# Moving the small products between projection groups, and the reciprocal ahead of the peaks, in a fused Perceiver block

## The chip, the cores and the metric

The kernel runs on 1 core of one Trainium2 chip. The metric is the device time of one execution in microseconds (us); three runs of the kernel before gave 2118.65 us as their median (2117.56 to 2120.82). TensorE (PE) multiplies matrices into PSUM, an accumulator of 8 banks of 512 float32 columns; VectorE (DVE), ScalarE (ACT) and GpSimd (POOL) work elementwise; SyncE (SP) issues the loads. Each engine runs its own list of instructions in order, and semaphores tie the lists together.

## The reference

Two layers, each cross-attention, self-mixing and a feed-forward part, on x of 2 x 256 tokens with 256 channels. The change touches only the two cross-attentions to a context of 2 x 4096 rows: the first has 8 heads and an output bias, the second 16 heads and a bias on the scores.

```python
q = (x @ Wq).reshape(B, N, HEADS, DIM_HEAD)              # first layer
k = (context @ Wk).reshape(B, M, HEADS, DIM_HEAD)
v = (context @ Wv).reshape(B, M, HEADS, DIM_HEAD)
sim = jnp.einsum('bihd,bjhd->bhij', q, k) * SCALE
attn = jax.nn.softmax(sim, axis=-1)
out = jnp.einsum('bhij,bjhd->bihd', attn, v).reshape(B, N, INNER)
return out @ Wo + bo
...
scores = jnp.einsum('bhqd,bhkd->bhqk', q, k) * D_MODEL ** (-0.5) + attn_bias    # second layer
weights = jax.nn.softmax(scores, axis=-1)
out = jnp.einsum('bhqk,bhkd->bhqd', weights, v)
...
x = x + _L0_xattn_ref(_layernorm(x, axis=-1), ctx_1024, ...)
x = x + _L0_attn_ref(_layernorm(x, axis=-1), ...)
x = x + _L0_ffn_ref(_layernorm(x, axis=-1), ...)
x = x + _L1_xattn_ref(_layernorm(x, axis=-1), ctx_1024, ctx_1024, fside_1x1xSxS2_0, ...)
x = x + _L1_attn_ref(_layernorm(x, axis=-1), ...)
x = x + _L1_ffn_ref(_layernorm(x, axis=-1), ...)
```

## The kernel before

`build` runs six stages. Stages 0 and 3 are `cross_attention`, called "plain" (8 heads, so 8 steps) and "biased" (16 heads, 16 steps). A step is one pair of heads of one batch. The order of all work in a stage is written out by hand in `sweep` functions, one per engine, that are called once per round. Round `m` attends step `m` (exponentials, sums, weighing of the values), scores step `m + 1` (products of queries and keys, their maxima), and projects values for `m + 1` and keys for `m + 2`.

- **TensorE** goes over 8 groups `g`: `weigh(m, g)` (L381), two `scores` (L369), and between them pieces of the projections. A piece is 512 context rows of values (`("V", g)`, L329) or keys (`("K", g)`, L320). All pieces of a round go to one bank, `PIECE`, and each waits (`pe.wait_ge(piece_kept, ...)`, L338) until ScalarE has copied the piece before it. At the end of a round stand V6, V7, K5, K6 and K7, and with them five small things: `spread_sums` (the sums of the exponentials, added over partitions and spread, L392), `turn_peaks` (transposes of the maxima, L404), `spread_peaks` (L409), `queries` (L347) and `project` (the output projection, L417).
- **VectorE** evicts the scores with the bias in the biased stage (`scores_out`, L573), keeps the running maximum (`peak`, L587, two per 256 rows), and subtracts the peak (`lower`, L594) 4 steps ahead of their use (`AHEAD`). At the end of a round: `find_peaks` (L603, needs the turned maxima), `place_peaks` (a diagonal, L608, which `spread_peaks` needs), `shares` (the reciprocal of the sums, L599), `output` (heads times shares, L615, which `project` needs), four `lower` and `add` (L620).
- **ScalarE** copies pieces (`piece_out`, L497 and L508) and queries (`queries_out`, L513), evicts the scores in the plain stage (L519), and takes the exponentials (L524). GpSimd adds them up (L298).
- **SyncE** loads each step's weights when their last reader is done, and in one round of each stage (`SWITCH`) the context of the second batch, in four chunks behind V1, V3, V5 and V7.

The stage has one first round that only scores, then regular rounds (6 plain, 14 biased, one of each being `SWITCH`), a next to last one without keys, and a last one that only attends.

Of the kernel before, what the change touches and what calls it, by code (L numbers as in the profile page):

```python
# [160 lines left out]
def cross_attention(nc, c, k, tag, wqkv, w_out, b_out, ctx_t, biased, heads, scale):  # L161
# [11 lines left out]
    NP = 2 * NG  # L173
# [4 lines left out]
    with ExitStack() as stack:  # L178
# [76 lines left out]
        with nc.Block() as block:  # L255
# [57 lines left out]
            def _(pe):  # L313
# [20 lines left out]
                def piece(m, which):  # L334
                    if which not in pieces_of(m):
                        return
                    kind, g = which
                    pe.wait_ge(piece_kept, piece_count(m, which) - 1)  # L338
                    if kind == "V":
                        values(m + 1, g)  # L340
                    else:
                        keys(m + 2, g, PIECE)

                def queries(p):
                    pe.wait_ge(*loaded(p, wq_in))
                    for i in range(DC):
                        last = pe.matmul(c.ps[:, QUERIES, 0:S], W[:, 0, i, :], c.XNT[:, i, bass.ds(row(p) * S, S)],  # L347
                                         start=(i == 0), stop=(i == DC - 1))
                    last.then_inc(q_done, 1)
# [72 lines left out]
                def sweep(m, attending, scoring, more_keys):  # L422
                    for g in range(NG):
                        if attending:
                            weigh(m, g)
                        if not scoring:
                            for kp in (2 * g, 2 * g + 1):
                                if kp >= LAST_SUMS:
                                    add_up(m, kp)
                        if scoring:  # L430
                            if g in BEFORE_SCORES:
                                piece(m, BEFORE_SCORES[g])
                            scores(m + 1, 2 * g)
                            scores(m + 1, 2 * g + 1)
                            piece(m, AFTER_SCORES[g])
                    if attending:
                        spread_sums(m, scoring)
                    if scoring:
                        piece(m, ("V", 6))
                        turn_peaks(m + 1)  # L440
                        piece(m, ("V", 7))
                        spread_peaks(m + 1)
                    if more_keys:
                        piece(m, ("K", 5))
                        queries(m + 2)
                        piece(m, ("K", 6))
                    if attending:
                        project(m)
                    if more_keys:
                        piece(m, ("K", 7))  # L450

                def first_keys(g):
# [40 lines left out]
            @block.scalar  # L493
            def _(act):
                def keys_out(count, g, bank):
                    act.wait_ge(piece_done, count)
                    act.activation(KT[:, g * KG:(g + 1) * KG], c.ps[:, bank, :], ACT.Copy).then_inc(piece_kept, 1)  # L497

                def piece_out(m, which):
                    if which not in pieces_of(m):  # L500
                        return
                    kind, g = which
                    count = piece_count(m, which)
                    if kind == "K":
                        keys_out(count, g, PIECE)
                    else:
                        act.wait_ge(piece_done, count)
                        act.activation(VS[:, 4 * g:4 * g + 4, :].rearrange("p a n -> p (a n)"), c.ps[:, PIECE, :],  # L508
                                       ACT.Copy).then_inc(piece_kept, 1)

                def queries_out(p):
                    act.wait_ge(q_done, p + 1)
                    act.activation(QS[:, :], c.ps[:, QUERIES, 0:S], ACT.Copy, scale=scale).then_inc(q_kept, 1)  # L513

                def scores_out(p, kp, attending):
                    act.wait_ge(scores_done, NP * p + kp + 1)
                    if attending:
                        act.wait_ge(summed, NP * (p - 1) + max(kp, 1))
                    act.activation(both(E[:, kp, :, :, :]), scores_bank(kp), ACT.Copy).then_inc(scores_kept, 1)  # L519

                def exponential(p, kp):
                    act.wait_ge(lowered, NP * p + kp + 1)
                    at = both(E[:, kp, :, :, :])
                    act.activation(at, at, ACT.Exp).then_inc(exp_done, 1)  # L524

                def sweep(m, attending, scoring, more_keys):
                    for g in range(NG):
                        if scoring:
                            if g in BEFORE_SCORES:
                                piece_out(m, BEFORE_SCORES[g])  # L530
                            if not biased:
                                scores_out(m + 1, 2 * g, attending)
                                scores_out(m + 1, 2 * g + 1, attending)
                            piece_out(m, AFTER_SCORES[g])
                        if attending and 2 * g + AHEAD < NP:
                            exponential(m, 2 * g + AHEAD)
                            exponential(m, 2 * g + AHEAD + 1)
                    if scoring:
                        piece_out(m, ("V", 6))
                        piece_out(m, ("V", 7))  # L540
                        piece_out(m, ("K", 5))
                        if more_keys:
                            queries_out(m + 2)
                        piece_out(m, ("K", 6))
                        exponential(m + 1, 0)
                        exponential(m + 1, 1)
                        piece_out(m, ("K", 7))
                        exponential(m + 1, 2)
                        exponential(m + 1, 3)

                if b_out is not None:
                    act.dma_start(bo[:, :], b_out.rearrange("(o n) -> o n", o=1)).then_inc(rest_in, 16)
                norm_scalar(c, act, k)

                act.wait_ge(c.ln_std, k + 1)
                keys_out(NP * START + 1, 0, PIECE)
                keys_out(NP * START + 2, 1, PIECE + 1)
                queries_out(START)
                for g in range(2, NG):
                    keys_out(NP * START + g + 1, g, PIECE + g % 4)  # L560
                sweep(START - 1, False, True, True)
                with act.Fori(START, END - 2) as m:
                    sweep(m, True, True, True)
                sweep(END - 2, True, True, False)
                sweep(END - 1, True, False, False)

            @block.vector
            def _(dve):
# [28 lines left out]
                def shares(m):  # L597
                    dve.wait_ge(sums_spread, m + 1)
                    dve.reciprocal(SHARE[:, :], c.ps[:, SUMS_SPREAD, :]).then_inc(shares_done, 1)  # L599
# [21 lines left out]

                def sweep(m, attending, scoring):
                    for kp in range(NP):
                        if biased and attending and kp + AHEAD < NP:
                            lower(m, kp + AHEAD)
                        if scoring and kp > 0:
                            peak(m + 1, kp - 1, 0)
                        if scoring and biased:
                            scores_out(m + 1, kp, attending)
                            if kp > 0:  # L630
                                peak(m + 1, kp - 1, 1)
                        if not biased and attending and kp + AHEAD < NP:
                            lower(m, kp + AHEAD)
                        if scoring and not biased and kp > 0:
                            peak(m + 1, kp - 1, 1)
                    if scoring:
                        peak(m + 1, NP - 1, 0)
                        peak(m + 1, NP - 1, 1)
                    if scoring:
                        find_peaks(m + 1)  # L640
                        place_peaks(m + 1)
                    if attending:
                        shares(m)
                        output(m)
                    if scoring:
                        for kp in range(AHEAD):
                            lower(m + 1, kp)
                    if attending:
                        add(m)
# [1435 lines left out]
```

## Time and profile before

| | |
|---|---|
| median of 3 runs | 2118.65 us (2117.56 to 2120.82) |
| the profiled execution | 2118.65 us, its span 2116.9 us |
| PE busy | 1921.9 us, 91% |
| PE weight load busy | 1317.8 us, 62% |
| DVE busy | 1637.3 us, 77% |
| ACT busy | 830.5 us, 39% |
| POOL busy | 928.8 us, 44% |
| mean granted TensorE clock | 0.947 |

The span is from the first to the last instruction. The plain stage ends near 570 us and the biased one runs from about 900 to 1980 us. Busy shares are means over stages with different limits, so the argument looks at single rounds. A busy TensorE holds modelled ends of pipelined matmuls; starts are the safer thing to read. In the timeline a row gives start, length, engine, line and operation, what is written and read, and how many instructions are merged; in brackets stands the idle time before it and what ended that.

### The profile page before, as it was taken

What the parts mean: (1) busy time and instruction counts of PE and PEld (TensorE: products, weight loads), DVE (VectorE), ACT (ScalarE), POOL (GpSimd) and SP (SyncE); (2) the same over time, 40 slices, a digit from 0 to 9 for tenths busy, and PEclk for the clock granted to TensorE, in tenths of its full rate; (3) what the DMA queues carried; (4) which work ended last, traced back from release to release, by engine and by line L of the source; (5) the groups of instructions that cost most, each with busy time, mean ns of one, the idle gap of its engine ahead of it and who ended that gap; (6) DMA issues with size and microseconds to landing.
All of it is one profiled execution on the core that took longest, in us unless ns stands there. A gap on an engine that the chain in (4) does not pass through costs nothing. (4 is left out here: it accounts for less than half of the span.)

```text
span 2116.9 us, 34534 instructions
## 1 busy us (share of the span) xinstructions
PE 1921.9 (91%) x12560; PEld 1317.8 (62%) x12562; DVE 1637.3 (77%) x2131; ACT 830.5 (39%) x1108; POOL 928.8 (44%) x438
## 2 busy tenths in 40 slices
PE   8999999999758889989999999999999999997526
PEld 5666666666338768656666666666666666664224
DVE  3576666767586356679999999999999999999562
ACT  3665655656330135223433334333343333434101
POOL 0454655546450034006555465554655546555100
PEclk9999999999869689999999999999999999999758
DMA  2000200000100063000000000110000000000001
GB/s 107 8 13 5 67 32 12 12 0 9 49 0 1 2 240 89 11 8 1 12 12 12 12 0 12 52 52 2 10 12 12 12 0 12 12 8 6 20 0 50
DMA packets 27717, 52.45 MB, mean 25 GB/s; under 512 B 4227, under 2 KB 15252, under 8 KB 27156
## 3 DMA queue, kind: packets, MB, share of 16 engines
q1 hardware_dynamic: 27200, 51.60, 7.5%
q8 instruction: 34, 0.56, 0.1%
q10 hardware_dynamic: 468, 0.16, 0.0%
q14 instruction: 15, 0.12, 0.0%
HBM read 51.23 MB, written 0.52 MB: 24 GB/s over the span
## 5 line engine op out<-in xcount | busy, mean ns | idle before, releaser
L298 POOL TENSOR_TENSOR biased_sums<-biased_sums,biased_scores 128x1024 f32<-128x1024 f32 x218 | 515.4, 2364 | 182.5 <-ACT biased_scores L524 165.7
L573 DVE TENSOR_TENSOR biased_scores<-ps,bias 128x1024 f32<-128x1024 f32 x256 | 311.7, 1218 | 51.8 <-PE ps L369 44.6
L587 DVE TENSOR_TENSOR ps<-ps,biased_scores 128x512 f32<-128x512 f32 x480 | 332.7, 693 | 4.1
L594 DVE TENSOR_TENSOR biased_scores<-biased_scores,ps 128x1024 f32<-128x1024 f32 x256 | 305.4, 1212 | 1.2 <-PE ps L409 1.2
L298 POOL TENSOR_TENSOR plain_sums<-plain_sums,plain_scores 128x1024 f32<-128x1024 f32 x106 | 250.5, 2363 | 80.9 <-ACT plain_scores L524 71.5
L329 PEld LDWEIGHTS ps<-weights_again,context_again 128*128 128x128 f32 x2048 | 239.6, 192 | 48.0 <-issue 34.0
L329 PE MATMUL ps<-weights_again,context_again 128*128 128x128 f32 x2048 | 262.0, 281 | 2.7 <-ACT biased_keys L497 1.4
L369 PE MATMUL ps<-biased_queries,biased_keys 64*128 64x256 f32 x2048 | 257.7, 390 | 5.9 <-DVE biased_scores L573 5.1
L524 ACT ACTIVATE biased_scores<-biased_scores 128x1024 f32<-128x1024 f32 x256 | 256.6, 1049 | 14.8 <-DVE biased_scores L594 13.8
L320 PE MATMUL ps<-context_again,weights_again 128*128 128x512 f32 x512 | 252.9, 617 | 4.8 <-PEq L1312 2.4
L587 DVE TENSOR_TENSOR ps<-ps,plain_scores 128x512 f32<-128x512 f32 x240 | 167.4, 698 | 115.5 <-ACT plain_scores L519 111.2
L381 PE MATMUL ps<-biased_scores,biased_values 128*64 128x256 f32 x2048 | 250.4, 386 | 1.9 <-ACT biased_scores L524 1.4
L369 PEld LDWEIGHTS ps<-biased_queries,biased_keys 64*128 64x128 f32 x2048 | 186.8, 186 | 62.4 <-issue 20.4
L497 ACT ACTIVATE biased_keys<-ps 128x512 f32<-128x512 f32 x128 | 76.5, 597 | 355.0 <-PE ps L320 355.0
L381 PEld LDWEIGHTS ps<-biased_scores,biased_values 128*64 128x64 f32 x2048 | 135.5, 136 | 123.5 <-issue 60.0
L508 ACT ACTIVATE biased_values<-ps 128x512 f32<-128x512 f32 x128 | 76.5, 598 | 310.5 <-PE ps L329 310.5
L298 POOL TENSOR_TENSOR biased_sums<-biased_scores 128x1024 f32<-128x1024 f32 x16 | 38.0, 2373 | 355.9 <-ACT biased_scores L524 355.9
L320 PEld LDWEIGHTS ps<-context_again,weights_again 128*128 128x128 f32 x512 | 88.6, 190 | 107.6 <-issue 92.4
L594 DVE TENSOR_TENSOR plain_scores<-plain_scores,ps 128x1024 f32<-128x1024 f32 x128 | 152.1, 1212 | 1.7 <-PE ps L409 1.7
L519 ACT ACTIVATE plain_scores<-ps 128x1024 f32<-128x1024 f32 x128 | 124.0, 1020 | 42.8 <-PE ps L369 42.7
L329 PEld LDWEIGHTS ps<-weights,context 128*128 128x128 f32 x1024 | 119.2, 191 | 29.1 <-issue 16.5
L329 PE MATMUL ps<-weights,context 128*128 128x128 f32 x1024 | 131.2, 281 | 4.7 <-ACT plain_values L508 3.4
(360 smaller groups left out, 2318.9 us busy)
## 6 DMA issues: line engine op xcount, KB each, us to landing
context<-in_ctx_t SPq DMA_DIRECT2D x8, 1024.0 KB, 5.3
moe_w<-in_moe_w SPq DMA_DIRECT2D x32, 256.0 KB, 2.8
context_again<-in_ctx_t SPq DMA_DIRECT2D x8, 1024.0 KB, 6.4
weights_again<-in_wqkv SPq DMA_DIRECT2D x45, 128.0 KB, 2.3
bias<-in_fside SPq DMA_DIRECT2D x1, 4096.0 KB, 22.2
biased_w_out<-in_w_out SPq DMA_DIRECT2D x16, 256.0 KB, 2.7
weights<-in_wqkv SPq DMA_DIRECT2D x21, 128.0 KB, 2.2
plain_w_out<-in_w_out SPq DMA_DIRECT2D x8, 256.0 KB, 2.8
```

Source lines behind the costliest of these rows:

```text
L298: pool.tensor_tensor(both(SUM[:, :, :, :]), both((E[:, 0] if kp == 1 else SUM)[:, :, :, :]), both(E[:, kp, :, :, :]), ALU.add).then_inc(su ...
L320: last = pe.matmul(c.ps[:, bank, :], W[:, 1, i, :], CT[:, i, g * KG:(g + 1) * KG], start=(i == 0), stop=(i == DC - 1))
L329: last = pe.matmul(c.ps[:, PIECE, n * P:(n + 1) * P], CT[:, i, g * KG + n * P:g * KG + (n + 1) * P], W[:, 2, i, :], start=(i == 0), stop=( ...
L369: last = pe.matmul(out, KT[half, at:at + P], QS[half, :].rearrange("p (t j) -> p t j", t=2), start=True, stop=True)
L381: last = pe.matmul(c.ps[n * HD:(n + 1) * HD, OUT, h * S:(h + 1) * S], VS[:, 2 * kp + n, h * HD:(h + 1) * HD], E[:, kp, 2 * h:2 * h + 2, n, :],
L497: act.activation(KT[:, g * KG:(g + 1) * KG], c.ps[:, bank, :], ACT.Copy).then_inc(piece_kept, 1)
L508: act.activation(VS[:, 4 * g:4 * g + 4, :].rearrange("p a n -> p (a n)"), c.ps[:, PIECE, :], ACT.Copy).then_inc(piece_kept, 1)
L519: act.activation(both(E[:, kp, :, :, :]), scores_bank(kp), ACT.Copy).then_inc(scores_kept, 1)
L524: act.activation(at, at, ACT.Exp).then_inc(exp_done, 1)
L573: dve.tensor_tensor(E[:, kp, :, :, :].rearrange("p (h t) n j -> p h t (n j)", h=2), scores_bank(kp).rearrange("p (h t n) -> p h t n", h=2, ...
L587: ins = dve.tensor_tensor(to, highest, E[:, kp, :, n, :], ALU.max)
L594: dve.tensor_tensor(at, at, c.ps[:, LOWER, :].rearrange("p (a j) -> p a j", a=HQ).unsqueeze(2) .to_broadcast([P, HQ, 2, P]), ALU.add).then ...
```

## The change

The change moves instructions and adds or removes none of the arithmetic. On TensorE V6 goes ahead of `spread_sums`, V7 ahead of `turn_peaks`, K5 ahead of `spread_peaks`; `project` goes ahead of K6 and `queries` behind it. On ScalarE the exponentials 0 and 1 are put around the copy of K6 and the queries' copy behind them. On VectorE the reciprocal goes ahead of finding and placing the peaks, and in the biased stage each lowering goes behind the eviction of the scores and both maxima.

```diff
@@ TensorE, sweep
+                    if scoring:
+                        piece(m, ("V", 6))
                     if attending:
                         spread_sums(m, scoring)
                     if scoring:
-                        piece(m, ("V", 6))
+                        piece(m, ("V", 7))
                         turn_peaks(m + 1)
-                        piece(m, ("V", 7))
+                        piece(m, ("K", 5))
                         spread_peaks(m + 1)
-                    if more_keys:
-                        piece(m, ("K", 5))
-                        queries(m + 2)
-                        piece(m, ("K", 6))
                     if attending:
                         project(m)
                     if more_keys:
+                        piece(m, ("K", 6))
+                        queries(m + 2)
                         piece(m, ("K", 7))
@@ ScalarE, sweep
                         piece_out(m, ("K", 5))
+                        exponential(m + 1, 0)
+                        piece_out(m, ("K", 6))
+                        exponential(m + 1, 1)
                         if more_keys:
                             queries_out(m + 2)
-                        piece_out(m, ("K", 6))
-                        exponential(m + 1, 0)
-                        exponential(m + 1, 1)
                         piece_out(m, ("K", 7))
@@ VectorE, sweep
                     for kp in range(NP):
-                        if biased and attending and kp + AHEAD < NP:
-                            lower(m, kp + AHEAD)
                         if scoring and kp > 0:
                             peak(m + 1, kp - 1, 0)
                         if scoring and biased:
                             scores_out(m + 1, kp, attending)
                             if kp > 0:
                                 peak(m + 1, kp - 1, 1)
-                        if not biased and attending and kp + AHEAD < NP:
+                        if attending and kp + AHEAD < NP:
                             lower(m, kp + AHEAD)
...
+                    if attending:
+                        shares(m)
                     if scoring:
                         find_peaks(m + 1)
                         place_peaks(m + 1)
                     if attending:
-                        shares(m)
                         output(m)
```

TensorE's list at the end of a regular biased round, from K4 to K7. L320 are K pieces, L329 V pieces; rows of register arithmetic between them are not shown. Before:

```order
L320 MATMUL ps<-context_again,weights_again 128x512 x2
L392 MATMUL ps<-biased_sums_folded,ones 128x512
L329 MATMUL ps<-weights_again,context_again 128x128 x8
L404 MATMUL ps<-ident,biased_peaks 128x128 x4
L329 MATMUL ps<-weights_again,context_again 128x128 x8
L409 MATMUL ps<-biased_peaks_diagonal,ones 128x512
L320 MATMUL ps<-context_again,weights_again 128x512 x2
L347 MATMUL ps<-XNT,weights_again 128x256
L320 MATMUL ps<-context_again,weights_again 128x512 x2
L417 MATMUL ps<-biased_w_out,biased_heads_out 128x256 x4
L320 MATMUL ps<-context_again,weights_again 128x512 x2
```

And the same place now:

```order
L320 MATMUL ps<-context_again,weights_again 128x512 x2
L329 MATMUL ps<-weights_again,context_again 128x128 x8
L392 MATMUL ps<-biased_sums_folded,ones 128x512
L329 MATMUL ps<-weights_again,context_again 128x128 x8
L404 MATMUL ps<-ident,biased_peaks 128x128 x4
L320 MATMUL ps<-context_again,weights_again 128x512 x2
L409 MATMUL ps<-biased_peaks_diagonal,ones 128x512
L417 MATMUL ps<-biased_w_out,biased_heads_out 128x256 x4
L320 MATMUL ps<-context_again,weights_again 128x512 x2
L347 MATMUL ps<-XNT,weights_again 128x256
L320 MATMUL ps<-context_again,weights_again 128x512 x2
```

Nothing stands between K4 and V6 any more; the spreading of the peaks and the output projection stand together between K5 and K6.

VectorE's list at the end of a regular plain round, the difference (the biased round has the same move):

```order
 L587 TENSOR_TENSOR plain_peaks<-ps,plain_scores 128x512
+L599 RECIPROCAL plain_shares<-ps 128x512
 L603 TENSOR_REDUCE ps<-ps 128x4
 L608 TENSOR_TENSOR plain_peaks_diagonal<-ident,ps 128x512
-L599 RECIPROCAL plain_shares<-ps 128x512
 L615 TENSOR_TENSOR plain_heads_out<-ps,plain_shares 128x512
```

The reciprocal moved from behind the diagonal to ahead of the finding of the peaks.

## Rows read from the trace of the kernel before

**Rows 1.** Windows: one biased, one plain round; columns window, length, busy by engine, clock.
```profile
1205.30:1271.60 66.30, 65.87 (x438) 43.85 (x437) 62.28 (x71) 25.06 (x33) 36.73 (x16) 1.00 0.03 10
135.50:201.70 66.20, 65.95 (x439) 43.88 (x438) 45.33 (x55) 40.56 (x49) 36.69 (x16) 1.00 0.03 10
```

**Rows 2.** Waits in the same biased round, VectorE: total us, times, longest.
```profile
DVE biased_scores L573 <- PE ps L369: 2.8, 3, 1.9
```

**Rows 3.** Timeline of TensorE at the end of a biased round, K4 to weighing.
```profile
1264.40 1.98 PE L320 MATMUL ps<-context_again,weights_again 128*128 128x512 f32 x4
1266.22 1.02 PE L392 MATMUL ps<-biased_sums_folded,ones 128*128 128x512 f32 x2
1267.08 2.04 PE L329 MATMUL ps<-weights_again,context_again 128*128 128x128 f32 x16
1269.55 0.66 PE L404 MATMUL ps<-ident,biased_peaks 128*128 128x128 f32 x4 [0.43 <-DVE biased_peaks L587]
1270.04 1.95 PE L329 MATMUL ps<-weights_again,context_again 128*128 128x128 f32 x16
...
1272.69 1.97 PE L320 MATMUL ps<-context_again,weights_again 128*128 128x512 f32 x4
...
1275.36 1.97 PE L320 MATMUL ps<-context_again,weights_again 128*128 128x512 f32 x4
1277.17 1.89 PE L417 MATMUL ps<-biased_w_out,biased_heads_out 128*128 128x256 f32 x8
1278.90 1.88 PE L320 MATMUL ps<-context_again,weights_again 128*128 128x512 f32 x4
1280.71 1.95 PE L381 MATMUL ps<-biased_scores,biased_values 128*64 128x256 f32 x16
```

**Rows 4.** Timeline of VectorE at the same place.
```profile
1261.04 1.21 DVE L573 TENSOR_TENSOR biased_scores<-ps,bias 128x1024 f32<-128x1024 f32 x1
...
1263.74 1.23 DVE L573 TENSOR_TENSOR biased_scores<-ps,bias 128x1024 f32<-128x1024 f32 x1
...
1266.21 1.21 DVE L573 TENSOR_TENSOR biased_scores<-ps,bias 128x1024 f32<-128x1024 f32 x1
...
1268.80 0.69 DVE L587 TENSOR_TENSOR biased_peaks<-ps,biased_scores 128x512 f32<-128x512 f32 x1
1270.24 0.70 DVE L603 TENSOR_REDUCE ps<-ps 128x4 f32<-128x512 f32 x1 [0.75 <-PE ps L404]
1270.98 0.69 DVE L608 TENSOR_TENSOR biased_peaks_diagonal<-ident,ps 128x512 f32<-128x512 f32 x1
1271.58 3.35 DVE L599 RECIPROCAL biased_shares<-ps 128x512 f32<-128x512 f32 x1
...
1275.64 4.61 DVE L594 TENSOR_TENSOR biased_scores<-biased_scores,ps 128x1024 f32<-128x1024 f32 x4
```

**Rows 5.** Timeline of TensorE, the biased stage's first round: K4 and V6.
```profile
932.16 1.98 PE L320 MATMUL ps<-context_again,weights_again 128*128 128x512 f32 x4
...
934.83 2.05 PE L329 MATMUL ps<-weights_again,context_again 128*128 128x128 f32 x16 [0.69 <-ACT biased_keys L497]
```

**Rows 6.** Timeline of TensorE, a plain round: V6, turns, V7, next weighing.
```profile
131.64 2.04 PE L329 MATMUL ps<-weights,context 128*128 128x128 f32 x16
133.52 0.60 PE L404 MATMUL ps<-ident,plain_peaks 128*128 128x128 f32 x4
134.37 2.05 PE L329 MATMUL ps<-weights,context 128*128 128x128 f32 x16 [0.25 <-ACT plain_values L508]
...
145.14 1.08 PE L381 MATMUL ps<-plain_scores,plain_values 128*64 128x256 f32 x8
```

**Rows 7.** Timeline of TensorE, K6 in both `SWITCH` rounds.
```profile
274.01 1.95 PE L320 MATMUL ps<-context,weights 128*128 128x512 f32 x4 [1.72 <-DMA context<-in_ctx_t]
...
1409.91 1.95 PE L320 MATMUL ps<-context_again,weights_again 128*128 128x512 f32 x4 [1.79 <-DMA context_again<-in_ctx_t]
```

**Rows 8.** Timeline of TensorE, the biased stage's next to last round: sums, V6.
```profile
1929.66 1.10 PE L392 MATMUL ps<-biased_sums_folded,ones 128*128 128x512 f32 x2 [1.42 <-DVE biased_scores L573]
1930.59 1.95 PE L329 MATMUL ps<-weights_again,context_again 128*128 128x128 f32 x16
```

## The prediction

> **What bounds the kernel now.** The page's busy table first: TensorE 91%, VectorE 77%. The chain that ended last names only the final stage, which the change does not touch, so I went to one round of each cross-attention stage with the view by windows. There TensorE is busy for 65.87 of 66.30 us in the biased stage and 65.95 of 66.20 in the plain one, at a granted clock of 1.00; VectorE has 62.28 and 45.33 us [rows 1]. The timeline of the end of a round shows why: from group to group TensorE is back to back, and its only idle stretch is 0.43 us ahead of the turning of the maxima [rows 3]. A round lasts 66.3 us and there are 14 regular ones in the biased stage and 6 in the plain one (one of each holds the reload of the context); so 0.1 us per round is worth 2 us.
>
> The reader should look at what stands *between* the projection groups. All of them (V6, V7, K5, K6, K7) write one bank, and the next may begin only when ScalarE has copied the last one out. With K4 at 0 the starts in the biased round are: V6 2.68, V7 5.64, K5 8.29, K6 10.96, K7 14.50, next round's first weighing 16.31 [rows 3]. A group takes 1.81 (K7 to weighing), the copy and its two hand-overs 0.86 more; a product over 512 columns takes 0.86 (sums to V6), the four turns 0.49, the output projection 1.73. So sums, turns, spreading of peaks, queries and output projection are fillers under the copies. That the copy and not the filler sets K4 to V6 is seen in the first round of the stage, which has no sums: K4 to V6 takes 2.67 there too, and the wait is put to ScalarE's copy [rows 5].
>
> **TensorE's new order.** Five copies, same five fillers, each moved one place. Before: K4 (sums 0.86) V6 (turns 0.49) V7 (peaks 0.86) K5 (queries 0.86) K6 (output 1.73) K7. After: K4 (nothing) V6 (sums) V7 (turns) K5 (peaks and output, 2.59) K6 (queries) K7. No instruction is added, but a bare gap of 0.86 appears, and the two longest fillers lie under one copy, which needs only 0.86. Starts after the change:
> V6 2.68, as before. V7: 1.88 (plain V6 to turns) plus 0.86 of sums = 2.74, 5.42; the plain round has 2.73 with the short filler [rows 6], so the copy asks the same. K5: 2.65 after V7 (as now [rows 3]), 8.07, with turns under the copy. K5 is through at 9.88, and peaks could start then.
>
> **VectorE's new order at the end of a round.** The reciprocal of 3.35 us now goes ahead of finding the peaks, and TensorE's spreading of the peaks waits for the diagonal. Biased: the last maximum starts at 4.40 now [rows 4]. It is late by part of a lowering, because lowering k+4 now stands behind the eviction of scores k: in VectorE's wait at the round's start lowering 4 used to be done free, and now it is 1.13 of work inside the round. The distances 2.70 and 2.47 between evictions 13, 14 and 15 show 0.24 of waiting that takes up some of it, so 0.89 stays (bounds 0 and 1.13): last maximum 5.29, reciprocal 0.60 on at 5.89. Sums are there at 2.68+1.88+1.02+0.03 = 5.61, earlier. Finding starts 3.26 later (3.35 less the 0.09 by which two unlinked instructions overlap, 0.69 against 0.60), 9.15; placing 0.74 on, 9.89; it ends after 0.69, and TensorE sees it 0.06 later (1269.49 to 1269.55), 10.64 [rows 3, 4]. So TensorE idles 0.76 behind K5, more than its gap ahead of the turns, which goes. Peaks take 0.93, the slot of the sums where they start cold in the next to last round [rows 8], output 1.73: K6 at 13.30; with 1.81+0.86, K7 15.97; weighing 17.78. **+1.47 us** a round (1.40 with a slot of 0.86; 1.19 without the lowering's shift).
> Plain: lowering keeps its place. Before 131.64-2.68 to 145.14 = 16.18 [rows 6]. The turns start at 133.52 without waiting, so the maxima are long done; reciprocal with the sums at 5.61, finding 8.87, placing 9.61, ended 10.30, TensorE 10.36, peaks and output to 13.02, K7 15.69, weighing 17.50: **+1.32**.
>
> **Other edits.** ScalarE: exponential 0 moves ahead of the K6 copy. Lowering 0 can start when the peaks are spread, 10.64+1.02+0.03 = 11.69, ends 12.90, the exponential (1.05 by the page's group for L524) ends 13.95; K6's products end at 15.11, so the copy does not wait. If it did, each us would reach K7. Exponential 1 follows that copy, 15.75+1.05 = 16.8, before the weighing at 17.78 that reads it; the queries' copy behind it is read only by the scores. The output product waits for the heads, placed one instruction behind the diagonal, so ready during the spreading. Queues: the weight loads follow the queries and K7 as before, the first of them earlier against K7; no DMA comes later against its reader. Evicting scores ahead of lowering gives TensorE its banks 1.13 earlier, but its scores do not wait for them in a regular round (back to back [rows 1]), so I count nothing; bounds 0 and minus 0.43, all the idle time that TensorE has in a biased round. Each lowering comes up to 1.13+0.60 later, but it runs 4 of 16 steps ahead of its weighing, a quarter of 49.99 us, hence nothing. First rounds of a stage (no attending): two bare gaps and one of 0.37 before and after, nothing, within 0.5.
>
> **Reload rounds.** K6 waits 1.79 us (biased) and 1.72 (plain) for the context [rows 7]. K6 now comes 2.34 and 2.19 later, so these waits go whole: 1.47-1.79 = -0.32, and 1.32-1.72 = -0.40.
>
> **Next to last rounds.** No K pieces, so VectorE's chain sets the pace (TensorE waits for its evictions [rows 8]). Last maximum to first lowering: 6.84 now (1268.80 to 1275.64 [rows 4]), after 0.60+3.26+0.74+0.69+0.06+1.02+0.03 = 6.40. Plain -0.44; biased -0.44+1.13 = +0.69, as nothing takes up the lowering there.
>
> **Sum.** 13 x 1.47 = 19.1; -0.3; +0.7; 5 x 1.32 = 6.6; -0.4; -0.4: +25.3 us. The profiled run took 2118.65 us, its span 2116.9 and 1.75 around it, and is itself the median. Forecast 2143.9.
>
> **Rivals.**
> *Filler only.* The reciprocal's place costs nothing, peaks go right behind K5: 9.88+0.86+1.73+2.67+1.81 = 16.95, that is +0.64 and +0.77. With reload rounds -1.15 and -0.95 and +0.25 for the last ones: 8.3+3.9-1.2-1.0+0.3 = +10.3, 2129. For it: VectorE might be faster through the chain than summed; against it: 0.76 and 0.48 us would have to vanish from five measured lengths.
> *VectorE becomes the bound in the biased rounds.* Then the lowering costs its full 1.13 a round, not the 0.28 (5.89-5.61) that reaches the reciprocal: 13 x 0.85 = +11, 2155. For it VectorE's 94%; against it its three waits, 2.8 us in a round [rows 2], of which only 1.1 is used up.
> *Faster: VectorE sets the pace already and TensorE has room.* Then bare gaps on TensorE cost nothing, and scores served earlier end VectorE's waits behind the first (2.8-1.89, the 1.89 being the first), 14 x 0.9 = 12.7, with both reload waits 3.5: 2102. It decides where TensorE, delayed, would catch up inside the round. Against it: from the first weighing to K4 there are 66.30-16.31 = 49.99 us for 26 groups, 1.92 each, about one group's own slot, and in the plain rounds TensorE has the same length with VectorE at 68%.
> The Trainium skill, "Perfetto Trace Analysis", Identifying the Most-Contended Engine, speaks for this rival: it says that matmul occupancy is no measure of TensorE's headroom, and that weight loading should be used, which by rows 1 is 43.85 of 66.30 us, 66%, below VectorE's 94%. By that rule TensorE would have a third in hand and the sum would be that rival's; I let the back-to-back starts decide.
> *No change.* Something outside the rounds' ends takes the delay up; I know of no row for it.
>
> **Chances.** Forecast 0.76 (own range 2138 to 2149), filler only 0.08, VectorE the bound 0.08, faster 0.04, no change 0.04. What a measurement tells from no change is 0.2%, some 4 us; so faster 0.04, same 0.04, slower 0.92. The range goes from the filler case, 2129, to 2151: it leaves out most of 0.16.
>
> **What would show it.** Starts in the changed profile, from K4: V6 still 2.68 and now with idle time put to the K4 copy; V7 5.4; K5 8.1; peaks 10.6 behind an idle 0.7 put to VectorE's diagonal; weighing 17.8; a round of 67.8 biased, 67.5 plain; no DMA wait at K6. Wrong if peaks follow K5 without idle (filler only), if scores in the biased round wait for evictions (VectorE the bound), or if a round is 66.3 or shorter.

## The result, and the profile after

The changed kernel takes 2152.73 us (median of 5 runs, 2150.01 to 2159.76) against 2118.65 (2117.56 to 2124.37). The ratio is 1.0163, 95% interval 1.014 to 1.0185, so 30 to 39 us slower. The medians lie 34.1 us apart. The forecast was +25.3 us, 2143.9, in a range from 2129 to 2151: the direction came as forecast, the size did not, and the time lies just outside the range.

| | before | after |
|---|---|---|
| profiled execution / its span | 2118.65 / 2116.9 us | 2159.08 / 2157.3 us |
| PE busy | 1921.9 us | 1940.9 us |
| DVE busy | 1637.3 us | 1633.2 us |
| a regular plain round | 66.16 us | 67.47 us |
| a regular biased round | 66.30 us | 68.54 us |
| biased: K4 to the next weighing | 16.31 us | 17.48 us |
| biased: first weighing to K4 | 49.99 us | 51.06 us |

The lengths of rounds are the distances between the starts of VectorE's additions to X, one per round. The profiled execution is one of the longer ones; the last section says where its time went. The end of a round answers to [rows 3]; the timeline of TensorE in the changed kernel, from K4:

```profile
1285.20 1.98 PE L320 MATMUL ps<-context_again,weights_again 128*128 128x512 f32 x4
1287.87 2.05 PE L329 MATMUL ps<-weights_again,context_again 128*128 128x128 f32 x16 [0.69 <-ACT biased_keys L497]
1289.76 1.02 PE L392 MATMUL ps<-biased_sums_folded,ones 128*128 128x512 f32 x2
1290.62 2.04 PE L329 MATMUL ps<-weights_again,context_again 128*128 128x128 f32 x16
1292.49 0.60 PE L404 MATMUL ps<-ident,biased_peaks 128*128 128x128 f32 x4
1293.34 1.99 PE L320 MATMUL ps<-context_again,weights_again 128*128 128x512 f32 x4 [0.25 <-ACT biased_values L508]
1295.51 1.13 PE L409 MATMUL ps<-biased_peaks_diagonal,ones 128*128 128x512 f32 x2 [0.18 <-DVE biased_peaks_diagonal L608]
1296.47 1.89 PE L417 MATMUL ps<-biased_w_out,biased_heads_out 128*128 128x256 f32 x8
1298.19 1.88 PE L320 MATMUL ps<-context_again,weights_again 128*128 128x512 f32 x4
1299.91 1.03 PE L347 MATMUL ps<-XNT,weights_again 128*128 x4
1300.78 1.97 PE L320 MATMUL ps<-context_again,weights_again 128*128 128x512 f32 x4
1302.68 1.95 PE L381 MATMUL ps<-biased_scores,biased_values 128*64 128x256 f32 x16
```

From K4: V6 2.67 behind a bare wait for ScalarE's copy, V7 5.42, K5 8.14, peaks 10.31, K6 12.99, K7 15.58, weighing 17.48. The bare gap is there, and so is the wait of the peaks for VectorE's diagonal. VectorE at the same place, to be read against [rows 4]:

```profile
1289.60 0.69 DVE L587 TENSOR_TENSOR biased_peaks<-ps,biased_scores 128x512 f32<-128x512 f32 x1
1290.82 3.36 DVE L599 RECIPROCAL biased_shares<-ps 128x512 f32<-128x512 f32 x1 [0.53 <-PE ps L392]
1294.09 0.64 DVE L603 TENSOR_REDUCE ps<-ps 128x4 f32<-128x512 f32 x1
1294.76 0.69 DVE L608 TENSOR_TENSOR biased_peaks_diagonal<-ident,ps 128x512 f32<-128x512 f32 x1
```

The last maximum starts 4.40 after K4, exactly as before, not the 5.29 of the forecast, and the reciprocal waits for the sums, not for VectorE. So the end of a biased round takes what had been forecast for the plain one (17.50 us from K4 to the weighing), and is 1.17 longer than before. The rest of the loss, 1.07, is inside the round, where the forecast had counted nothing. All idle stretches of TensorE from 1303 to 1345 us, by its timeline:

```profile
1320.31 1.98 PE L320 MATMUL ps<-context_again,weights_again 128*128 128x512 f32 x4 [0.20 <-ACT biased_values L508]
1342.30 1.98 PE L320 MATMUL ps<-context_again,weights_again 128*128 128x512 f32 x4 [0.73 <-ACT biased_values L508]
```

These are K0 and K2. Only one group of scores stands between each of them and a V piece (V2, V5), and they wait for ScalarE to copy it. By starts, K0 comes 2.20 and K2 2.73 us after the scores ahead of it, where both came 1.93 after them before: 0.27 and 0.80, the 1.07 in full. ScalarE's timeline ahead of the second one:

```profile
1337.25 1.06 ACT L524 ACTIVATE biased_scores<-biased_scores 128x1024 f32<-128x1024 f32 x1 [0.83 <-DVE biased_scores L594]
1340.70 1.06 ACT L524 ACTIVATE biased_scores<-biased_scores 128x1024 f32<-128x1024 f32 x1 [2.40 <-DVE biased_scores L594]
1341.67 0.58 ACT L508 ACTIVATE biased_values<-ps 128x512 f32<-128x512 f32 x1
```

The copy starts right behind the exponential, without idle time of its own: V5's products had ended before. The exponential stood ahead of it in ScalarE's list and had waited 2.40 us for the lowering (L594). The same stands ahead of V2's copy. Over the whole run the page's group for L524 in the biased stage shows that new wait, 243.6 us where before it had 13.8:

```profile
L524 ACT ACTIVATE biased_scores<-biased_scores 128x1024 f32<-128x1024 f32 x256 | 268.2, 1053 | 244.6 <-DVE biased_scores L594 243.6
L320 PE MATMUL ps<-context_again,weights_again 128*128 128x512 f32 x512 | 253.0, 617 | 19.3 <-ACT biased_values L508 16.7
```

Most of the 243.6 is hidden; what is not lies in the second row, where TensorE's K pieces waited 16.7 us for ScalarE's copies of V.

### The profile page after: what moved, and what is told of

It is laid out like the page before. It is cut to its first block and busy times, and to the rows that moved or that the text cites. A ratio compares the mean times of both kernels' runs of the same rounds, so it can differ in the third digit from the quotient of the medians.

```text
span 2157.3 us, 34519 instructions
## 1 busy us (share of the span) xinstructions
PE 1940.9 (90%) x12560; PEld 1322.9 (61%) x12562; DVE 1633.2 (76%) x2131; ACT 838.4 (39%) x1108; POOL 928.3 (43%) x438
## 5 line engine op out<-in xcount | busy, mean ns | idle before, releaser
L524 ACT ACTIVATE biased_scores<-biased_scores 128x1024 f32<-128x1024 f32 x256 | 268.2, 1053 | 244.6 <-DVE biased_scores L594 243.6
L594 DVE TENSOR_TENSOR biased_scores<-biased_scores,ps 128x1024 f32<-128x1024 f32 x256 | 305.0, 1211 | 11.9 <-PE ps L409 11.9
L329 PEld LDWEIGHTS ps<-weights_again,context_again 128*128 128x128 f32 x2048 | 238.2, 192 | 70.7 <-issue 34.0
L329 PE MATMUL ps<-weights_again,context_again 128*128 128x128 f32 x2048 | 262.5, 281 | 13.5 <-ACT biased_keys L497 11.0
L320 PE MATMUL ps<-context_again,weights_again 128*128 128x512 f32 x512 | 253.0, 617 | 19.3 <-ACT biased_values L508 16.7
L320 PEld LDWEIGHTS ps<-context_again,weights_again 128*128 128x128 f32 x512 | 88.7, 190 | 117.5 <-issue 88.7
L594 DVE TENSOR_TENSOR plain_scores<-plain_scores,ps 128x1024 f32<-128x1024 f32 x128 | 152.1, 1211 | 6.0 <-PE ps L409 6.0
L329 PEld LDWEIGHTS ps<-weights,context 128*128 128x128 f32 x1024 | 119.1, 192 | 35.7 <-issue 16.0
L329 PE MATMUL ps<-weights,context 128*128 128x128 f32 x1024 | 131.3, 281 | 7.6 <-ACT plain_keys L497 5.5
```

Of the source, the lines that this page charges most:

```text
L320: last = pe.matmul(c.ps[:, bank, :], W[:, 1, i, :], CT[:, i, g * KG:(g + 1) * KG], start=(i == 0), stop=(i == DC - 1))
L329: last = pe.matmul(c.ps[:, PIECE, n * P:(n + 1) * P], CT[:, i, g * KG + n * P:g * KG + (n + 1) * P], W[:, 2, i, :], start=(i == 0), stop=( ...
L594: dve.tensor_tensor(at, at, c.ps[:, LOWER, :].rearrange("p (a j) -> p a j", a=HQ).unsqueeze(2) .to_broadcast([P, HQ, 2, P]), ALU.add).then ...
```

## Experiments

**Theory A**: the move of the lowering costs about 1.07 us a biased round through ScalarE's queue, and the new order at the end of a round about 1.2 to 1.3 in both stages. **Theory B**: the lowering's place is harmless or works only through the last maximum, the idle time in the body comes with the new end. **Theory C**: VectorE has become the bound. The first four kernels ran together beside the kernel before (2119.64 us there), the last two together (2118.58 there).

**1. The lowering's move alone**, on the kernel before.

```diff
-                        if biased and attending and kp + AHEAD < NP:
-                            lower(m, kp + AHEAD)
...
-                        if not biased and attending and kp + AHEAD < NP:
+                        if attending and kp + AHEAD < NP:
                             lower(m, kp + AHEAD)
```

> The kernel before with one part of the change alone: in the biased stage each lowering stands behind the eviction of the scores and both maxima. Theory A (ScalarE's copy of V3 and V5 waits behind an exponential that now waits for the later lowering, and TensorE's K0 and K2 wait for that copy): a biased round grows by 1.0 to 1.1 us, with idle time on TensorE ahead of K0 and K2 put to ScalarE's copy, so 14 x 1.07 plus some 2 for the next to last round, +17 us, 2136. Theory B (the lowering's place only shifts the last maximum, and the body's idle time comes from the new order at the end of a round): a biased round grows by 0.9 at the turning of the maxima and has no idle ahead of K0 and K2, +12; or nothing at all where the shift is absorbed.

The expectation names V3 and V5; the order of the lists makes it V2 and V5, and K1, which follows V3, never waited. Measured: 2134.96 us, ratio 1.008 (1.0064 to 1.0097). A biased round 67.38, +1.08; plain 66.17, unchanged. TensorE's idle stretches in its timeline:

```profile
1236.87 1.98 PE L320 MATMUL ps<-context_again,weights_again 128*128 128x512 f32 x4 [0.21 <-ACT biased_values L508]
1258.86 1.98 PE L320 MATMUL ps<-context_again,weights_again 128*128 128x512 f32 x4 [0.74 <-ACT biased_values L508]
1275.45 0.66 PE L404 MATMUL ps<-ident,biased_peaks 128*128 128x128 f32 x4 [0.43 <-DVE biased_peaks L587]
```

The first two are those of the whole change; the third is the one of [rows 3], neither longer nor shorter. So the later maxima are absorbed by the same delay of TensorE. B falls.

**2. The whole change but the lowering's move.**

```diff
+                        if biased and attending and kp + AHEAD < NP:
+                            lower(m, kp + AHEAD)
...
-                        if attending and kp + AHEAD < NP:
+                        if not biased and attending and kp + AHEAD < NP:
                             lower(m, kp + AHEAD)
```

> The changed kernel with the lowering of the biased stage back in its old place. Theory A: the body of a biased round is back to 26 groups without idle, only the end of the round is longer, as in the plain stage: a round of 67.4 to 67.5 in both stages, +1.15 to 1.2 us on 66.3, against 68.5 with the whole change. Sum: 13 x 1.17 + 5 x 1.31 with the reload rounds at minus 0.7 each, about +20, 2138. Theory B: a biased round stays at 68.5 and the time at 2152.

Measured: 2142.72 us, ratio 1.0099 (1.0078 to 1.012); rounds of 67.47 in both stages, and no idle time in the body. The median is 4.7 over the expected time. The four executions spread from 2136.84 to 2147.09; the profiled one is the longest of them and spent 4.1 us more than the kernel before in the delta-rule stage, whose code is the same in all kernels (last section). The parts add up in the biased round: 1.08 + 1.17 = 2.25, against 2.24 for the whole.

**3. The whole change, with ScalarE's V copies ahead of the late exponential.**

```diff
-                            if g in BEFORE_SCORES:
+                            if g in BEFORE_SCORES and not (biased and attending):
                                 piece_out(m, BEFORE_SCORES[g])
...
                             exponential(m, 2 * g + AHEAD)
+                            if scoring and biased and g + 1 in BEFORE_SCORES:
+                                piece_out(m, BEFORE_SCORES[g + 1])
                             exponential(m, 2 * g + AHEAD + 1)
```

> The whole change, lowering behind the evictions included; only ScalarE's order differs: in the biased stage the copies of V2, V3 and V5 stand ahead of the second of the two exponentials that stood ahead of them. Theory A: the idle time ahead of K0 and K2 goes though VectorE's order is that of the change, a round of 67.5, 2138 us like the kernel without the lowering's move. Theory C (VectorE is the bound through the full 1.13 us of lowering that now lies inside the round): the copies' place does not matter, the round stays at 68.5, 2152 us.

Measured: 2143.81 us, ratio 1.0117 (1.01 to 1.0133); a biased round 67.60 against 68.54, with VectorE's list word for word that of the change. TensorE idles no more ahead of K0 and K2, but the last maximum comes late, and the peaks wait longer (K4 stands at 1275.72):

```profile
1280.88 0.69 DVE L589 TENSOR_TENSOR biased_peaks<-ps,biased_scores 128x512 f32<-128x512 f32 x1
1281.49 3.35 DVE L601 RECIPROCAL biased_shares<-ps 128x512 f32<-128x512 f32 x1
1286.16 1.13 PE L409 MATMUL ps<-biased_peaks_diagonal,ones 128*128 128x512 f32 x2 [0.31 <-DVE biased_peaks_diagonal L610]
```

The last maximum starts 5.16 after K4 (4.40 in the changed kernel, 5.29 in the forecast), and the reciprocal follows it without a wait for the sums. So the shift that the forecast had counted with 0.28 us is there once TensorE's own delay no longer covers it, and costs 0.13: the peaks wait 0.31 in place of 0.18. C falls: with all of the lowering still inside the round, 0.94 of 1.07 us come back by moving copies of 0.6 us each. The round came as expected within 0.1; the median lies 5.8 over the expected 2138, the profiled execution, 2140.40, lies 2.4 over it.

**4. The reciprocal back behind the placing of the peaks**, on the kernel of experiment 2.

```diff
-                    if attending:
-                        shares(m)
                     if scoring:
                         find_peaks(m + 1)
                         place_peaks(m + 1)
                     if attending:
+                        shares(m)
                         output(m)
```

> The changed kernel with the lowering back in its old place and the reciprocal back behind the placing of the peaks; TensorE's and ScalarE's order is that of the change. Worked out as in the prediction: the peaks can be spread right behind K5, but the output projection, which stands between K5 and K6, needs the heads: placing 8.6, reciprocal 9.2, heads done 13.4 after K4, so K6 at 15.2 in place of 12.5 to 13. A round of 69 to 69.7 in both stages, in all some 2118.65 + 18 x 3.1 = 2170 to 2185 us. If the rival holds that the reciprocal's place is what makes the end of a round long, the time falls below that of the kernel with all but the lowering, 2138.

Measured: 2219.12 us, ratio 1.046 (1.0443 to 1.0478); a round of 71.53 in both stages. The sign came as expected, the size was missed by 2 us a round. The timeline of TensorE:

```profile
1256.77 1.02 PE L409 MATMUL ps<-biased_peaks_diagonal,ones 128*128 128x512 f32 x2
1260.37 2.58 PE L417 MATMUL ps<-biased_w_out,biased_heads_out 128*128 128x256 f32 x8 [2.58 <-DVE biased_heads_out L615]
1262.73 3.01 PE L320 MATMUL ps<-context_again,weights_again 128*128 128x512 f32 x4
1265.58 1.03 PE L347 MATMUL ps<-XNT,weights_again 128*128 x4
1266.44 1.97 PE L320 MATMUL ps<-context_again,weights_again 128*128 128x512 f32 x4
1268.34 1.95 PE L381 MATMUL ps<-biased_scores,biased_values 128*64 128x256 f32 x16
```

Peaks follow K5 at once, and the output projection starts 13.57 after K4 (1246.80), where 13.4 was worked out. But from its start to K6 it takes 2.36, and K6 to queries 2.85; in the changed kernel both are 1.72. The windows of that round show the clock, the third number from the end:

```profile
1256.00:1260.00 4.00, 1.79 (x5) 0.48 (x3) 3.90 (x3) 0.60 (x1) 0.00 (x0) 1.00 0.00 0
1260.00:1264.00 4.00, 3.63 (x10) 2.68 (x11) 4.00 (x5) 1.06 (x1) 0.00 (x0) 0.70 0.00 0
1264.00:1268.00 4.00, 4.00 (x11) 1.77 (x9) 2.47 (x3) 1.82 (x3) 0.60 (x1) 0.88 0.31 72
```

After the idle stretch the granted clock was 0.70 and 0.88 of full, that is part of the time at 1.2 GHz in place of 2.4. What this costs can be read from three of the 20 regular rounds, one plain and two biased, whose end has the same idle stretch of 2.58 us and no fall of the clock. One of them, three rows of the timeline and one window:

```profile
1403.43 1.97 PE L417 MATMUL ps<-biased_w_out,biased_heads_out 128*128 128x256 f32 x8 [2.58 <-DVE biased_heads_out L615]
1405.23 1.88 PE L320 MATMUL ps<-context_again,weights_again 128*128 128x512 f32 x4
1409.71 1.95 PE L381 MATMUL ps<-biased_scores,biased_values 128*64 128x256 f32 x16
1403.00:1407.00 4.00, 3.57 (x13) 2.44 (x14) 4.00 (x5) 1.06 (x1) 0.00 (x0) 1.00 0.05 14
```

From the output projection to the weighing it takes 6.28 us here and 7.97 in the round above: 1.69 for the clock. The round that begins at each of these three ends is 69.84 long, near the 69 to 69.7 expected. Of the 4.06 us that the usual round has over experiment 2's 67.47, the later output is 2.30 (13.57 against 11.27 after K4, as in the changed kernel), the clock 1.69, and the last 0.07 is the output projection's own slot. With this order on TensorE, the reciprocal's move is worth 4 us a round.

**5. The bare gap alone**: V6 ahead of the sums on TensorE, all else as before.

```diff
+                    if scoring:
+                        piece(m, ("V", 6))
                     if attending:
                         spread_sums(m, scoring)
                     if scoring:
-                        piece(m, ("V", 6))
                         turn_peaks(m + 1)
```

> The kernel before with one exchange: V6 ahead of the spreading of the sums, on TensorE alone. It measures the bare gap without the rest. Filler account: V6 stays at 2.68 us after K4; sums (0.86) and turns (0.49) then stand together under the copy of V6, and the wait for the last maximum (0.43 to 0.66 now) is covered: V7 at 1.88+0.86+0.49 after V6, 5.9 in place of 5.64 biased and in place of 5.41 plain. +0.27 and +0.5 a round, so 14 x 0.27 + 6 x 0.5 = +7 us, 2125. Rival (the bare gap costs its full 0.86 whatever else is covered): +0.86 a round, +17 us, 2136.

Measured: 2122.86 us, ratio 1.0023 (1.0015 to 1.0032). Rounds of 66.51 in both stages: +0.21 biased, +0.35 plain, where +0.27 and +0.5 were expected. The gap of 0.86 does not cost 0.86: V6 starts 2.67 after K4 with or without the sums ahead of it. Behind V6 the sums now cover the copy of V6 and the wait for the last maximum, and V7 starts at 5.85 in both stages, where it stood at 5.64 (biased) and 5.41 (plain).

**6. V7 in a second bank**, the one that the last scores have left, with the small products and the reciprocal placed anew, on the kernel before.

```diff
-                    pe.wait_ge(piece_kept, piece_count(m, which) - 1)
+                    if which == ("V", 7):
+                        pe.wait_ge(scores_kept, NP * (m + 1) + NP)
+                    else:
+                        pe.wait_ge(piece_kept, piece_count(m, which) - (2 if which == ("K", 5) else 1))
                     if kind == "V":
-                        values(m + 1, g)
+                        values(m + 1, g, QUERIES if g == 7 else PIECE)
...
                     pe.wait_ge(*loaded(p, wq_in))
+                    if spare:
+                        pe.wait_ge(piece_kept, values_count(p - 1, 7))
...
                         piece(m, ("V", 6))
+                        piece(m, ("V", 7))
                         turn_peaks(m + 1)
-                        piece(m, ("V", 7))
-                        spread_peaks(m + 1)
                     if more_keys:
                         piece(m, ("K", 5))
-                        queries(m + 2)
+                        queries(m + 2, True)
                         piece(m, ("K", 6))
+                    if scoring:
+                        spread_peaks(m + 1)
...
+                    if attending:
+                        shares(m)
                     if scoring:
                         find_peaks(m + 1)
                         place_peaks(m + 1)
                     if attending:
-                        shares(m)
                         output(m)
```

> The kernel before, with V7 sent to the bank that the last scores have just left (the queries' bank), so that it need not wait for the copy of V6, and the small products placed anew: K4, sums, V6, V7, turns, K5, queries, K6, spreading of peaks, output projection, K7; the reciprocal goes ahead of finding the peaks, ScalarE's order is that of before. If the waits for copies are what separates the end of a round from TensorE's own work: five groups of 1.81 and fillers of 4.80 and K4's 1.81 make 15.66 us in place of 16.31 (biased) and 16.18 (plain), so 65.65 a round, 14 x 0.65 + 6 x 0.5 = 12 us less, 2106.5. Rival (VectorE's chain to the first lowering takes over, since peaks are spread later): the first weighing waits for exponential 1, and a round is 66.3 or longer, 2118 or more.

Measured: 2108.54 us, ratio 0.9951 (0.9938 to 0.9964), faster than both kernels. Rounds of 65.70 in both stages (65.65 expected). The windows view of one biased round, whose columns are those of [rows 1]:

```profile
1210.00:1275.70 65.70, 65.62 (x438) 44.06 (x436) 62.11 (x70) 25.30 (x33) 36.76 (x17) 1.00 0.03 10
```

TensorE has 0.08 us of idle left. Rows of the timelines at the end of that round:

```profile
1258.93 3.83 PE L329 MATMUL ps<-weights_again,context_again 128*128 128x128 f32 x32
1268.48 4.62 DVE L601 TENSOR_TENSOR biased_scores<-biased_scores,ps 128x1024 f32<-128x1024 f32 x4 [2.00 <-PE ps L414]
1273.02 0.68 DVE L627 TENSOR_TENSOR X<-ps,X 128x512 f32 x1
1273.85 2.00 PE L374 MATMUL ps<-biased_queries,biased_keys 64*128 64x256 f32 x16
```

V6 and V7 are one row: V7 does not wait for the copy of V6. The rival, VectorE's chain, shows at its edge. VectorE waits 2.00 us for the peaks, and the first scores start 2.03 us after the weighing (1271.82), 0.16 more than before or in the changed kernel. The profile names no releaser for these scores; in the kernel they wait, among others, for VectorE's addition to X, which ends at 1273.70. The Trainium skill, "Perfetto Trace Analysis", Matmuls, advises that independent groups rotate through PSUM banks so that the copy of one overlaps the products of the next; this run agrees in that V7 follows V6 at once. The round is 0.60 us shorter than before for the second bank and the new places together; what each of them gives alone was not measured.

## Why the prediction missed, step by step

- **V6 behind a bare gap, V7 5.42, K5 8.07**: measured 2.67, 5.42, 8.14. Held.
- **The chain reciprocal, finding, placing, peaks**: 10.36 for a reciprocal that waits for the sums, measured 10.31 in the biased round. Held; the plain round was forecast at +1.32 and measured +1.31.
- **"It is late by part of a lowering ... so 0.89 stays"**: failed. The last maximum stands at 4.40 from K4 as before. The shift was measured against an undelayed TensorE; the same edit delayed TensorE by more. Where that delay is taken away it shows as 0.13 us (experiment 3), not 0.28. The end of a biased round grew by 1.17 in place of 1.47.
- **"Each lowering comes up to 1.13+0.60 later, but it runs 4 of 16 steps ahead of its weighing ..., hence nothing"**: this is the step that made the forecast too small. It asked only whether the weighing still gets its exponential in time. It does: TensorE's weighing waits 1.1 us for exponentials in the whole biased stage. But the exponential is queued on ScalarE ahead of the copies of V2 and V5, and K0 and K2 wait for these. That is 1.07 us a round where the sum had 0, shown from both sides: the move alone brings 1.08 (experiment 1), all but the move has none of it (experiment 2), and copies ahead of the exponential give 0.94 of it back (experiment 3). Less the 0.30 by which the end of the round was counted too long, it leaves the 0.77 a round that the forecast lacked.
- **The exponential ahead of the K6 copy does not delay it**: held. ScalarE idles 1.13 us ahead of that copy.
- **Reload rounds**: the waits for the context are gone, as said. With the missed 1.07 the biased one is no gain.
- **Next to last biased round**: +0.69 forecast, as -0.44 for the chain and +1.13 for the lowering. Measured from its first weighing to its addition to X it is +0.88, and the nearness is luck. Up to the last maximum it grew by 0.31 only (54.04 to 54.35), not by 1.13. From the last maximum to the first lowering it grew by 0.56 (6.84 to 7.40) in place of shrinking. TensorE waited 3.88 us for the diagonal, the spreading of the peaks then took 2.08 us where it had taken 1.02, and the granted clock was 0.51, one half, from 1981 to 1985 us, where before it was 1.00 through that place. The clock was not in the sum. The spreading before and after:

```profile
1936.37 1.02 PE L409 MATMUL ps<-biased_peaks_diagonal,ones 128*128 128x512 f32 x2
1979.20 2.08 PE L409 MATMUL ps<-biased_peaks_diagonal,ones 128*128 128x512 f32 x2 [3.88 <-DVE biased_peaks_diagonal L608]
```

- **First biased round**: forecast nothing, measured -1.19 from K4 to the first weighing (16.98 to 15.79): the wait for the last maximum ahead of the turns (1.42) is covered by V7.

In numbers of rounds, each from weighing to weighing: the regular biased ones +29.6 (13 x 2.24 = 29.1, the rest mostly the one with the reload), the next to last +0.9, the first -1.2; the regular plain ones +5.9, the next to last -0.6: +34.6. The forecast's 25.3 plus 13 x 0.77 is 35.3. The profiled run lost 40.4 us of span; 4.4 of it is the delta-rule stage, and 1.4 lies outside these rounds and is not traced to the change.

Of the rivals, "filler only" fell: peaks do wait behind K5, and K4 to the weighing takes 17.48 us, not 16.95. "VectorE becomes the bound" named a time (2155) near the measured one, with the wrong mechanism: VectorE waits more in a biased round than before (5.1 us in place of the 2.8 of [rows 2]), and experiment 3 takes the loss away without touching it. "Faster, TensorE has room" fell: by the starts of its groups, what TensorE was delayed by (1.17 at the end and 1.07 inside) is what the round grew by. The prediction read the Trainium skill, "Perfetto Trace Analysis", Identifying the Most-Contended Engine, by weight loading alone; the section names beside it the share of peak arithmetic, which was not worked out. Weights load for 43.77 of 68.54 us in the changed round and 44.06 of 65.70 in experiment 6, so here the lower share did not mean room.

## What to carry to other kernels

When an instruction is made later, look not only at who reads its result but at what is queued behind each reader: here the wait of an exponential that nobody was in a hurry for reached TensorE through a copy that had nothing to do with it. Small products between groups that share a bank are covers for the copy; count them against the copy's length one by one. Of the kernels run here only the one that put a group in a second bank was faster than the kernel before.

## What was not expected of the hardware

- The granted clock can turn a wait into more than a wait. In experiment 4 an idle stretch of 2.58 us was followed by stretches at 0.70 and 0.88 and cost 1.65 to 1.69 us more, in 17 of the 20 regular rounds; in the other three the same stretch left the clock at 1.00. In the kernel before, 3.0 us idle in the next to last round, at the same kind of place, left it at 1.00 too. What decides between the two stays open. The Trainium skill, "TensorE: Matmul & The Clock Gate", What's actually happening, says that the throttled state is the default and activity lifts it; the rows agree in that the clock fell behind idle stretches and rose again under work.
- The delta-rule stage, the same code in all kernels, took 176.70 us before, 181.06 after, 175.87, 180.82, 176.76, 180.57, 174.74 and 176.27 in the experiments in their order, with a granted clock of 0.69 or 0.70 in the three long ones and 0.72 or 0.73 in the others. That is up to 6 us with nothing changed in it. The five runs of the changed kernel spread over 10 us: two near 2160, with a mean granted clock of 0.940 and 0.941, and three from 2150 to 2153, with 0.946. So effects of a few us are read here from the lengths of rounds and not from one execution's time.
